# GpSimd's order where attention opens, and the place of the exponentials' table load

### What is the reference?

```python
x = _layernorm(x + _L0_attn_ref(x, ...))   # gated convolution block
x = _layernorm(x + _L0_ffn_ref(x, ...))    # 8 experts, top 2: silu(x w1) * (x w3) @ w2
x = _layernorm(x + _L1_attn_ref(x, ...))   # linear attention
x = _layernorm(x + _L1_ffn_ref(x, ...))    # MLP, SiLU and exact GELU

def _L1_attn_ref(x, Wqkv, bqkv, Wout, bout, omega):
    ...
    q_prime = _feature_map(q, omega)       # exp(t @ omega - 0.5 * sum(t * t))
    k_prime = _feature_map(k, omega)
    k_sum = jnp.sum(k_prime, axis=2)
    denominator = jnp.einsum('bhnm,bhm->bhn', q_prime, k_sum)[..., None]
    k_v = jnp.einsum('bhnm,bhnd->bhmd', k_prime, v)
    numerator = jnp.einsum('bhnm,bhmd->bhnd', q_prime, k_v)
    out = numerator / (denominator + 1e-06)
    return out.reshape(b, n, d) @ Wout + bout
```

### Which lines change?

Only GpSimd's and ScalarE's lists change. On GpSimd the low part of batch 0 goes ahead of the root of batch 1; the low part of batch 1, store 36 and the root of batch 2 go ahead of stores 37 and 38; and the five clears, with the wait ahead of them, go behind store 38. On ScalarE a one-column Exp is put behind the step that holds the last SiLU of the experts, `gate_row(38)`, and that step's `answer(35)`.

```diff
@@ GpSimd, attention_first()
                 x2_root(0)
                 store_answers(33)
                 store_answers(34)
+                low_x2(0)
                 x2_root(1)
-                low_x2(0)
                 store_answers(35)
                 answers_sum(2)
                 x2_residual(2)
+                low_x2(1)
+                store_answers(36)
+                x2_root(2)
+                store_answers(37)
+                store_answers(38)
                 pool.wait_ge(wt["ff_lo"], 2 * FF_TILES)
                 pool.memset(own_column, 0.0).then_inc(at["ones"], 1)
                 pool.wait_ge(at["ones"], 1)
                 for c in range(GROUP_HEADS):
                     last = pool.memset(own_column[:, c, c * HEAD_DIM:(c + 1) * HEAD_DIM], 1.0)
                 last.then_inc(at["ones"], 1)
-                store_answers(36)
-                store_answers(37)
-                low_x2(1)
-                store_answers(38)
-                x2_root(2)
                 answers_sum(3)
                 x2_residual(3)
@@ ScalarE
             expert_step(39)
+            nc.scalar.activation(touched[:, :], ones[:, 0:1], ACT.Exp)
             turned_x2(0)
             expert_step(40)
             biased_and_squared(0, 0)
```

### Where does the old version spend its time?

The page is one execution under the profiler, slowest core; times in us unless marked ns, Lnnn a source line. Parts: engine busy times, 40 slices in busy tenths (PEclk is TensorE's granted clock), DMA queues, the critical chain, the costliest instruction groups (busy, mean ns, idle before and its releaser), DMA issues.

```text
span 349.0 us, 9144 instructions
## 1 busy us (share of the span) xinstructions
PE 311.8 (89%) x2896; PEld 282.0 (81%) x2896; DVE 251.3 (72%) x841; ACT 190.4 (55%) x397; POOL 155.4 (45%) x227
## 2 busy tenths in 40 slices
PE   3989999977779999999977999998889999999990
PEld 2878989866669999898976677776779999999990
DVE  3848988875894578668763779878995678766832
ACT  3155776634554455454436566654757676776330
POOL 0014677862464745875688554221130443314211
PEclk9999999998899999999998999999999999999996
DMA  7991011020143625221500400000000000000000
GB/s 189 424 404 57 17 35 39 31 64 23 48 101 90 230 70 182 56 61 55 160 25 31 124 2 2 2 3 4 1 2 0 18 0 18 15 15 15 11 19 23
DMA packets 17036, 23.24 MB, mean 67 GB/s; under 512 B 3424, under 2 KB 14432, under 8 KB 16208
## 3 DMA queue, kind: packets, MB, share of 16 engines
q1 hardware_dynamic: 14000, 17.84, 16.2%
q0 software_dynamic: 2272, 4.69, 4.0%
q10 hardware_dynamic: 720, 0.14, 0.2%
HBM read 16.93 MB, written 6.73 MB: 68 GB/s over the span
## 4 chain that ended last, share of the span: by engine, by line
PE 54%; DVE 14%; issue 4%; ACT 3%; POOL 2%; DMA 1%; DVEq 0%; POOLq 0%; SPq 0%
PE ps L1964 8%; PE ps L1965 8%; PE ps L1794 6%; PE ps L1591 6%; PE ps L1593 4%; PE ps L1592 4%; PE ps L2027 3%; PE ps L1783 3%; PE ps L1908 2%; PE ps L1895 2%; PE ps L1925 2%; PE ps L1886 2%; DVE sb_stage L1322 1%; PE ps L1861 1%; DVE sb_rows_of L953 1%
## 5 line engine op out<-in xcount | busy, mean ns | idle before, releaser
L1964 PE MATMUL ps<-sb_w_hi,sb_fh_hi 128*128 128x256 f32 x256 | 61.2, 283 | 1.2 <-DVE sb_w_lo L923 0.6
L1965 PE MATMUL ps<-sb_w_lo,sb_fh_hi 128*128 128x256 f32 x256 | 59.8, 278 | 0.0
L1964 PEld LDWEIGHTS ps<-sb_w_hi,sb_fh_hi 128*128 128x128 f32 x256 | 48.2, 188 | 2.4 <-issue 1.1
L1965 PEld LDWEIGHTS ps<-sb_w_lo,sb_fh_hi 128*128 128x128 f32 x256 | 48.2, 188 | 0.0
L474 POOL DMA_INDIRECT routed<-sb_rows_of,sb_row x32 | 32.3, 1010 | 15.6 <-issue 10.3
L1591 PE MATMUL ps<-sb_w_hi,sb_rT_hi 128*128 x78 | 29.4, 377 | 5.5 <-ACT sb_stage L747 2.7
L1794 PE MATMUL ps<-sb_w,sb_stage 128*128 x234 | 33.6, 281 | 0.0
L614 POOL TENSOR_TENSOR sb_w_lo<-sb_x_in,sb_w_hi 128x256 fp32r<-128x256 f32 x24 | 17.5, 756 | 34.9 <-DVE sb_w_hi L1535 34.9
L566 POOL DMA_INDIRECT answers<-sb_stage x24 | 24.0, 999 | 15.2 <-issue 7.7
L1794 PEld LDWEIGHTS ps<-sb_w,sb_stage 128*128 128x128 f32 x234 | 30.0, 196 | 0.1
L458 POOL TENSOR_TENSOR sb_veps_h<-sb_mv_h,sb_eps 128x2 f32<-128x2 f32 x16 | 4.6, 285 | 53.8 <-DVE sb_mv_h L936 48.3
(11 more groups left out here) (290 smaller groups left out, 921.1 us busy)
## 6 DMA issues: line engine op xcount, KB each, us to landing
sb_stage<-in_w SPq DMA_DIRECT2D x2, 1408.0 KB, 13.3
sb_stage<-routed SPq DMA_DIRECT2D x24, 65.0 KB, 1.9
sb_w<-in_w SPq DMA_DIRECT2D x1, 1536.0 KB, 17.9
sb_x_in<-in_x_tok SPq DMA_DIRECT2D x1, 1024.0 KB, 8.9
sb_x_in<-in_ff_h SPq DMA_DIRECT2D x1, 1024.0 KB
sb_xT_in<-in_ff_h SPq DMA_DIRECT2D x1, 1024.0 KB
sb_got_first<-answers SPq DMA_DIRECT2D x4, 256.0 KB, 3.4
sb_w<-answers SPq DMA_DIRECT2D x4, 256.0 KB, 3.9
```

The costliest lines, as they stand in the source:

```text
L1964: mm(dst, w_hi, x_hi, start=start, stop=False)
L1965: last = mm(dst, w_hi, x_lo, start=False, stop=stop and exact)
```

### How long did it take before?

| What | Value |
|---|---|
| median of 3 runs | 351.43 us (349.97 to 351.49) |
| profiled execution | 350.83 us, span 349.0 us |
| TensorE busy | 311.8 us, 89% of the span |
| VectorE, ScalarE, GpSimd busy | 251.3, 190.4, 155.4 us |
| 180 to 194 us: TensorE, GpSimd busy | 9.09 of 14, 9.28 of 14 us |
| granted clock, 182 to 184 and 184 to 186 us | 0.56, 0.59 |
| granted clock, every 2 us from 186 to 196 us | 1.00 |
| 200 to 240 us: TensorE busy | 39.18 of 40 us |

### What did the forecast say?

The prediction took the GpSimd, VectorE and TensorE chain into batch 0's key sums as the bound. Waiting of +1.75 us, with a possible 1 to 2 us of low clock, led to 353.4 us, range 351.7 to 355.4 us.

### What happened to the run time?

The edit cost 0.53% of the run time.

The changed kernel took 353.04 us (median of 41 runs, 350.92 to 358.14), the kernel before 351.46 us beside it (41 runs, 348.47 to 353.69). The ratio is 1.0053, 95% interval 1.0036 to 1.0070: slower by 1.3 to 2.5 us. Ratios are estimated from fast executions alone and so are not exactly the quotients of the medians; three of the 41 executions of the changed kernel, at 357.94 to 358.14 us, were slow ones. The profiled execution of the changed kernel took 353.36 us with a span of 351.6 us, against 350.83 and 349.0 us before.

The account below looks back on a forecast made before the run.

Parts of the forecast that it names:

- The table load ahead of the copies cancels the earlier low part: ScalarE's copies of batch 0 come about 1.4 us later, so GpSimd's low part starts near 181 us as before: no gain.
- The clears hold VectorE, which holds TensorE: Until GpSimd's clears end near 192.0 us, VectorE waits at batch 0's biased values and TensorE at batch 1's values.
- The clears decide: On GpSimd the clears end near 192.0 instead of 185.0 us, and this sets when batch 0's key sums start.
- The sum of 1.75 us: After the clears, VectorE's remaining list puts the start of batch 0's key sums near 195.5 instead of 193.77 us.
- the low clock only an addition: A TensorE gap of nearly 4 us may bring back a stretch of low clock, adding 1 to 2 us.
- A shift of the first key sums reaches the end in full: TensorE is almost gapless from batch 0's key sums at 193.77 us to 240 us, so their shift carries through whole.
- Slower, not faster: Whole kernel: slower by over 0.5% had chance 0.58; faster by over 0.5%, 0.07, with 350.4 us if key sums start earlier.

### Why was the prediction right in its time and wrong in what decides?

The forecast was 353.4 us and the measurement 353.04 us, ratio 1.0053 (1.0036 to 1.0070). The main cause is this: the new order on GpSimd gathers TensorE's waits into one long idle piece, and behind it TensorE runs at half its clock. Moving the clears behind the last two stores held VectorE's first biased values for 4.91 us and TensorE for 4.94 us, after which the granted clock stood at 0.50 from 192 to 196 us. What the clock is worth was measured one step beside the changed kernel. With the clears put back, the residual of batch 3 behind the same two stores left an idle piece of 3.91 us, and the ratio was 1.0052 (1.0018 to 1.0086). With that piece filled by products that nobody reads, the results arrived at the same time, the clock stayed at 1.00 up to 200 us and the ratio was 1.0005 (0.9973 to 1.0038). In the traces the difference is 2.77 us. For the changed kernel itself the share is an estimate: with its own gap filled it took 352.67 us, ratio 1.0035 (1.0000 to 1.0070), with a filling about 1.15 us too long; from that trace about 0.6 of its 3.46 us are waiting and 2.9 are the clock.

Below, times are counted from the start of the root of batch 0 on GpSimd, the first root, in one traced execution each. The key sums of batches 0 and 1 are TensorE's products `key_sums(0)` and `key_sums(1)`.

- **The table load ahead of the copies cancels the earlier low part: right.** The low part of batch 0 started 4.70 us behind the first root instead of 4.79. Without the early load GpSimd's list ran 1.37 us earlier, and in the trace the key sums of batch 1 came 2.71 us earlier; the kernel then took 352.0 us, ratio 1.0022 (0.9982 to 1.0062), so the load's share of the loss is not settled.
- **The clears hold VectorE, which holds TensorE: right.** They were forecast to end 15.8 us behind the first root (192.0 - 176.23) and ended 15.1 us behind it (190.5 - 175.44). The low part of batch 1, with which that sum began, was not bound by ScalarE's copy as assumed but followed GpSimd's own residual, 9.2 us behind the first root (184.63 - 175.44) instead of 9.8.
- **"The clears decide": wrong.** With the clears alone put back the kernel took 353.16 us, ratio 1.0052, no better. The key sums of batch 0 have a second gate: they need biased values that stand behind the moments of batch 3, whose sum and residual stand on GpSimd behind the same two stores and started 0.55 us later than before (191.55 - 176.45 against 190.78 - 176.23). TensorE's idle piece then was 3.91 us and the clock fell all the same. With the clears back and the residual of batch 3 ahead of the two stores the time was 350.68 us, ratio 0.9994 (0.9968 to 1.0021).
- **The sum of 1.75 us as pure waiting along VectorE's list, with the low clock only an addition that "may" come: wrong in what it is made of.** VectorE had the last values that the key sums of batch 0 wait for 17.88 us behind the first root, 0.5 us later than before and not 1.75. TensorE, working through its own list at half clock, reached these key sums only at 20.18 us, where 19.3 had been forecast (195.5 - 176.23) and 17.54 was the time before. Its values, query features and key sums took 1.20, 2.09 and 1.91 us instead of 0.61, 1.15 and 1.08, and the key sums of batch 1 came 3.46 us later than before.
- **A shift of the first key sums reaches the end in full: wrong.** In the changed kernel 2.64 us at the key sums of batch 0 were 3.46 at those of batch 1. With the clears back and the residual of batch 3 ahead of the two stores, the 2.06 us gained over the kernel before at the first were 0.17 at the second, for the sum of batch 4 then waited 2.43 us for its answers, and a clock of 0.60 and 0.55 followed.
- **Slower, not faster: right.** The early root of batch 2 was there, 11.4 us behind the first instead of 13.9, and brought nothing, since its normalising stood on VectorE behind the biased values that waited for the clears.

That the forecast came within 0.4 us was in part luck: the waiting was put about 1.1 us too high, and the low clock, left out of the 1.75 us, cost more than that. Against it, the traced execution of the kernel before has a low clock of its own, 0.56 and 0.59 from 182 to 186 us, where the changed kernel's had 1.00.

What stays open: the traces differ by 3.46 us behind the first root, while the ratio stands for 1.9 us, so one traced execution each gives the mechanism and not its exact size. The mean granted clock of a whole span, over the executions behind the ratios, was 0.977 in the changed kernel and 0.978 and 0.979 in two groups of the kernel before, hardly lower. So the kernel before loses clock as well, and what differs may be mostly where. In its trace TensorE waited again behind its low stretch (0.66, 0.35 and 1.26 us), which could hide most of it; this is argued and not shown. Open too is why the low clock lasts for different times behind gaps of nearly one length (0.84 over 196 to 200 us in the changed kernel, 1.00 there without the early load, 0.50 with the clears back).

### What carries over to other kernels?

When an order is changed on an engine that feeds others, list for every moved instruction which engine's list waits for it, and what stands behind that waiting instruction. A signal that was in time may become the gate (the clears ended 0.7 us ahead of their reader before), and there may be a second one at the same stores.

Count TensorE's idle time not only as a sum but by its pieces, and read the granted clock behind them: one piece of about 4 to 5 us cost here a stretch at half clock on top of the wait. Short pieces are no guarantee. The kernel before had 0.56 and 0.59 from 182 to 186 us behind idle pieces of 0.60 and 1.22 us, and with the clears and the residual of batch 3 both ahead of the last two stores it fell behind one of 1.83 us, to 0.60 and 0.55. No run here holds the same idle time once in one piece and once in several. Where a piece can't be avoided, filling it with products that nobody reads tells what the clock costs; the filling has to end before the wait does.

### What did the runs show of the hardware that was not expected?

- The same arrival of results cost 2.77 us more or less by the clock alone. With the clears back, the key sums of batch 0 started 18.08 us behind the first root with TensorE idle for 3.91 us ahead of them, and 18.07 us behind it with this idle time filled by unread products; those of batch 1 started at 27.06 us unfilled and at 24.29 filled. The Trainium skill describes this pattern of waits and half clock for another kernel ("TensorE: Matmul & The Clock Gate", HAM oscillation); these traces agree with it.
- A table load cost 1.28 us and no more in the changed kernel: it began at 178.02 us and the next activation at 179.31. The Trainium skill adds a drain to it, about 2.66 us in total ("ScalarE: Activation LUTs", What ACT_TABLE_LOAD costs); these rows show none, and the measurement decides.
- GpSimd's stores to scattered rows cost it about 1.3 us each in a row, 0.97 us of work and 0.30 us of issue, so two of them took more of its time than all five clears (0.5 us).
